# One call of the attention loop moved: the output projection issued after the last part of the first half's scores

## What was changed

The call `scores(i, 0, 3)`, the last 8 matmuls of the first half's scores, is issued ahead of `out_proj(i - 2)` instead of behind it. The wait for `vev` in turn 2 stays with the projection. No instruction is added or taken away, and every semaphore wait stays.

```diff
@@ -1152,11 +1152,11 @@
                 scores(i, 0, 2)
                 if i == 1:
                     mod_gate(2)
+                scores(i, 0, 3)
                 if i >= 2:
                     if i == 2:
                         e.wait_ge(sm["vev"], 16)
                     out_proj(i - 2)
-                scores(i, 0, 3)
                 if i >= 1:
                     if i == 1:
                         e.wait_ge(sm["gmx"], 1)
                     if i >= 2:
                         e.wait_ge(sm["x1v"], 2 * (i - 1))
                     values(i - 1, 0, 16)
```

## The computation

```python
mod = (silu(c) @ wmod).reshape(4, 6, 1, -1)
sa, ca, ga, sb, cb, gb = (mod[:, j] for j in range(6))
ga, gb = (sign(g) * max(abs(g), 0.25) for g in (ga, gb))
h = layernorm(x) * (1 + ca) + sa                  # x: (4, 4096, 1024)
k, q, v = h @ Wk.T, h @ Wq.T, h @ Wv.T
e = q @ (k @ Wa.T).T                              # no scale
x = x + ga * (softmax(e) @ (v @ Wb.T))
h = layernorm(x) * (1 + cb) + sb
# fq: weights rounded to 8 bits with one scale per tensor; A, B of rank 16
h = gelu(h @ fq(W_fc).T + b_fc + 2 * (h @ A_fc.T) @ B_fc.T)        # 4096 wide
x = x + gb * (h @ fq(W_proj).T + b_proj + 2 * (h @ A_proj.T) @ B_proj.T)
```

## The kernel as it stood

| what | before |
|---|---|
| median, 3 runs | 1447.05 us |
| profiled execution, slowest core | 1428.03 us, span 1426.4 us |
| spans of the 8 cores | 1409.2 to 1426.4 us |
| TensorE matmuls busy | 1255.5 us (88%) |
| VectorE, ScalarE, GpSimd busy | 583.0, 373.0, 208.6 us |
| chain that ended last: PE, DMA, DVE | 67%, 12%, 11% |
| ScalarE exponential of one half, L942 | 1968 ns mean, 16 of them |
| mean granted TensorE clock, slowest core | 0.947 |

### One profiled run, no edit

One profiled execution on the slowest core, in us unless ns is written; L12 is line 12 of the kernel. 1 busy time (PEld: TensorE's weight loads), 2 busy tenths in 40 slices (PEclk: granted clock), 3 DMA queues, 4 the chain that ended last, 5 costly groups with the idle time before them and its releaser, 6 DMA issues.

```text
span 1426.4 us, 17413 instructions; the slowest of 8 cores (1409.2 to 1426.4 us)
## 1 busy us (share of the span) xinstructions
PE 1255.5 (88%) x6408; PEld 584.9 (41%) x6408; DVE 583.0 (41%) x983; ACT 373.0 (26%) x466; POOL 208.6 (15%) x201
## 2 busy tenths in 40 slices
PE   5754865689999899999999997999899989998997
PEld 2323432234444444444444443344344434443443
DVE  1453552444777777754555554103300320131011
ACT  3331444210211122234445540340042014102400
POOL 0121666220000000011111110100200110020001
PEclk9885988799999999999999998999999999999999
DMA  8654454652666566668887869801300220020001
GB/s 288 227 150 166 133 164 129 205 178 74 219 220 206 182 229 221 207 204 260 229 262 284 294 225 282 289 1 60 119 0 0 89 89 1 15 104 30 0 30 59
DMA packets 70162, 218.37 MB, mean 153 GB/s; under 512 B 7840, under 2 KB 16032, under 8 KB 70080
## 3 DMA queue, kind: packets, MB, share of 16 engines
q1 hardware_dynamic: 56400, 170.99, 37.0%
q0 software_dynamic: 13680, 46.28, 9.3%
HBM read 179.49 MB, written 37.75 MB: 152 GB/s over the span
## 4 chain that ended last, share of the span: by engine, by line
PE 67%; DMA 12%; DVE 11%; issue 6%; POOL 2%; ACT 1%; SPq 1%; DVEq 0%; ACTq 0%; POOLq 0%
PE PS L985 31%; PE PS L1233 16%; PE PS L1272 16%; DMA ST<-wfcT_in 3%; DMA q_sc<-QS 3%; DVE BC L656 2%; DMA R<-wq_in 2%; PE PS L1099 1%; POOL VT L407 1%; DVE MA L504 1%; DVE amt L607 1%; DVE mcol L727 1%; DMA ST<-wpjT_in 1%; DMA ST<-wmod_in 1%; DVE R L771 1%
## 5 line engine op out<-in xcount | busy, mean ns | idle before, releaser
L985 PE MATMUL PS<-KF,QS 128*128 128x512 bf16 x1024 | 240.4, 387 | 14.7 <-DMA QS<-q_sc 8.2
L985 PE MATMUL PS<-VT,R 128*128 128x512 bf16 x1024 | 234.9, 387 | 4.6 <-DVE BC L517 3.7
L1233 PE MATMUL PS<-R,KF 128*128 128x512 bf16 x1024 | 226.6, 379 | 0.0
L1272 PE MATMUL PS<-VT,R 128*128 128x512 bf16 x1024 | 226.3, 379 | 0.0
L974 ACT ACTIVATE R<-PS,bfc,qsc 128x512 bf16<-128x512 f32 x128 | 99.3, 777 | 285.8 <-PE PS L1233 285.8
L985 PEld LDWEIGHTS PS<-KF,QS 128*128 128x128 bf16 x1024 | 99.9, 100 | 130.7 <-issue 24.9
L985 PEld LDWEIGHTS PS<-VT,R 128*128 128x128 bf16 x1024 | 101.1, 99 | 127.1 <-issue 13.3
L1272 PEld LDWEIGHTS PS<-VT,R 128*128 128x128 bf16 x1024 | 99.5, 98 | 119.5 <-issue 1.7
L1233 PEld LDWEIGHTS PS<-R,KF 128*128 128x128 bf16 x1024 | 97.6, 98 | 120.5 <-issue 7.2
L985 PE MATMUL PS<-R,BC 128*128 128x512 bf16 (+1 forms) x416 | 101.3, 400 | 22.1 <-DVE R L771 13.4
L985 PE MATMUL PS<-R 128*128 128x512 bf16 x384 | 95.1, 404 | 12.4 <-ACT QS L859 9.2
(11 more groups left out here) (128 smaller groups left out, 1149.0 us busy)
## 6 DMA issues: line engine op xcount, KB each, us to landing
ST<-wfcT_in SPq DMA_DIRECT2D x46, 512.0 KB, 7.7
ST<-wpjT_in SPq DMA_DIRECT2D x42, 512.0 KB, 6.5
ST<-wmod_in SPq DMA_DIRECT2D x28, 512.0 KB, 5.7
R<-wpjT_in SPq DMA_DIRECT2D x22, 512.0 KB, 5.2
R<-wmod_in SPq DMA_DIRECT2D x20, 512.0 KB, 6.2
R<-wfcT_in SPq DMA_DIRECT2D x18, 512.0 KB, 8.0
ST<-x_in SPq DMA_DIRECT2D x17, 512.0 KB, 5.2
XR<-x_in POOLq DMA_DIRECT2D x16, 512.0 KB, 6.1
```

The costliest lines, as they stand in the source:

```text
L985: return e.matmul(out=out, lhsT=lhsT, rhs=rhs, start=(k == 0), stop=(k == n - 1))
L1233: i_ = e.matmul(out=bank(oc % 8), lhsT=KF[:, o:o + 128], rhs=h2(tb)[:, ic * 512:(ic + 1) * 512], start=False, stop=(ic == 7))
L1272: e.matmul(out=bank(BO + vc), lhsT=hid(hc)[:, tt * 128:(tt + 1) * 128], rhs=VT[:, o:o + 512], start=(hc == 0), stop=False)
```

## A guess before measuring

The prediction took TensorE to bound the kernel where the change acts: 13.2 us of added waits against about 5.6 removed, net about 7.5, less 1 to 2 absorbed, leaves 6 us. It forecast 1453 us, between 1441 and 1464 us.

## Measured

Run time went up by 0.75%.

The changed kernel is slower by 0.75%: the ratio to the kernel before is 1.0075, with a 95% interval of 1.0053 to 1.0097. Some runs were disturbed and are left out of the ratio. The profiled execution took 1446.5 us, with a span of 1444.7 us on the slowest core (core 1) and 1420.5 to 1444.7 us over the cores.

What follows compares the result with a forecast made beforehand.

Steps and rivals of the forecast that it cites:

- That TensorE bounds the kernel where the change acts: Attention loop: TensorE's matmuls follow each other almost without a gap and VectorE waits for it, so only TensorE's waits are summed.
- The removed wait for the heads: Projection in the loop: its wait for the evicted heads, about 5.6 us of 8.1 us, goes away.
- The added wait of the values for the two additions: Values' matmuls after the projection: they wait 0.94 us for banks 4 and 5, 13.2 us over fourteen turns.
- the prediction's two terms: TensorE's waits in the loop: about 5.6 us removed for the heads, 13.2 us added for the values.
- That the middle turns absorb 1 to 2 us: Some middle turns, which wait for VectorE later on anyway, may absorb 1 to 2 us of the net 7.5 us.
- VectorE's maximum comes about 1.5 us later: First half of a loop turn: its maximum moves about 1.5 us later with the additions, the exponential behind it too.
- The room before the second half's scores: Between the exponential's end and the second half's scores: about 0.7 us of room is left, so no new wait.
- The 1475 us: Case that the room before the second half's scores is used up in each turn: about 1475 us, no separate chance given.
- The sum: Whole kernel: net about 7.5 us added, 6 us after what the middle turns absorb, giving 1453 us.

## Looking back

### Why the prediction was right in its range and wrong in its main cause

**The main cause.** In turns 2 to 4 and 9 to 11 of the 16, where TensorE waited for VectorE's rescaling of the first half on every core already before the change, a chain that goes back and forth between the two engines sets the length of the turn: TensorE transposes the heads, VectorE evicts them, TensorE projects them, VectorE adds the result, takes the maximum, works on its weights, takes the second maximum and rescales, and TensorE waits for the rescaling to go on. The change put 8 matmuls of scores into that chain, between the eviction and the projection. VectorE's wait for the projection went from 2.14 to 3.51 us in turn 4, and the turn went from 36.21 to 37.59 us with all engines as busy as before (core 3). Of the 14.6 us that the loop grew by on the mean of the cores of the two profiles, 11.1 lie in these six turns. With the changed order in the six alone the kernel took 1.0048 times the time of before, in the other eight alone 1.0030; these two can't be told apart by their intervals, so that the six carry more rests on the lengths of the turns. Three runs show that it is VectorE's lateness. With the projection in PSUM banks of its own, so that the values waited for no addition, the kernel stayed at 1.0094 times the time of before. With VectorE's maximum moved into its wait for the projection, and the values waiting as long as in the changed kernel, it went to 0.9979 (0.9953 to 1.0004). With the old order and only two more VectorE instructions per turn it went to 1.0053.

**That TensorE bounds the kernel where the change acts.** True for turns 6 to 8 and in the main for the late ones (12 to 15), and said of all. The turns that it was read from were one of 6 to 8 and a late one. In turn 4 before the change TensorE was busy 35.39 of 36.21 us and VectorE 27.50, and still VectorE's part of the chain ended last: TensorE waited 0.63 us for the rescaling, 1.25 after the change. Where the maximum of the first half stood in VectorE's order, behind the additions, it waited with them though its scores were done. The Trainium skill, "PSUM — Partial Sum Buffer", section "Engine vs sequencer instructions", says that VectorE's queue is strict FIFO. The trace agrees: VectorE idled 3.51 us ahead of the additions, and once the maximum was placed ahead of them it began within that wait, after 1.79 us. The Trainium skill, "Perfetto Trace Analysis", section "Identifying the Most-Contended Engine", takes the engine with the highest occupancy as the most contended and says to optimize it first, but wants TensorE's headroom judged by other measures than its busy matmuls, among them the busy share of its weight loads. In turn 4 that warning counts: TensorE's matmuls were busy 35.39 us and its weight loads 17.94, VectorE 27.50. It was VectorE that, made later by 1.2 us a turn in the old order, lengthened turns 3 and 4 by 1.1 us each.

**The removed wait for the heads.** Forecast at 5.6 us in the loop; the waits for them fell from 9.8 to 2.7 us on the mean of the cores from 300 to 1000 us. Right in kind, a little too small: the rows that it was read from began at 450 us and left out turns 2 to 4.

**The added wait of the values for the two additions.** Forecast at 0.94 us in each of 14 turns from the tail, where the same order already stood, and measured at 0.94 or 0.95 in each on the slowest core. As a wait it was exact. As a cost it was only real where TensorE had no later wait: turn 7 went from 34.49 to 34.07 us, which is the removed 1.37 less the added 0.95, and to 33.31 us when the bank wait was taken away. In turns 12 to 15 TensorE's waits changed, on the mean of the cores, by 3.8 us more for the additions, 1.5 less for the heads and 1.1 more for the rescaling, and the turns grew by 3.1: there the prediction's two terms were most of it. In turn 4 the removal of the bank wait gave nothing.

**That the middle turns absorb 1 to 2 us.** This step failed, and with the wrong sign. The prediction took their wait for VectorE's rescaling as slack, into which TensorE's new wait would fall. That wait means that VectorE is the later one, and the change delayed it by 1.37 us a turn. The prediction had seen that VectorE's maximum comes about 1.5 us later, but followed it only to the exponential and not on to the rescaling. In place of 1 to 2 us less, the wait for the rescaling grew by 6.0 us, from 6.6 to 12.6 on the mean of the cores. Turns 9 to 11 grew by 6.8 us on the mean of the cores, turns 2 to 4 by 4.3.

**The room before the second half's scores.** Forecast at about 0.7 us; in a late turn of the changed kernel the exponential ended at 780.65 us (778.68 + 1.97) and the scores that need its banks began at 781.64. No new wait arose there. The 1475 us that the prediction gave for the case that this room is used up has no working in it, and no run bears on it.

**The sum.** About 6 us were forecast, and the ratio stands for 10.8 us (0.0075 of 1435.9). The 1453 us lie near the measured 1447.55 partly by luck: the sum was put on a median of three runs that was 11 us above that of twenty; on 1435.9 it would have given 1442. In the prediction's own terms the traces give 13.3 us added, 7.1 removed and 6.0 more for the rescaling, about 12 us; the forecast had 13.2, 5.6 and 1 to 2 less.

**What stays open.** Three turns at 1.37 us make 4.1, and turns 9 to 11 grew by 6.8. VectorE's waits in these turns account for it, on the mean of the cores: ahead of the two additions, for the projection or the residual rows, they went from 9.6 to 13.6 us, for TensorE's transposes from 14.2 to 15.9, and for the loads of weights and of their scales from 21.5 to 22.7. So the later projection alone makes 4.0 us, and the loads little more than 1. The traces don't show why the waits for transposes and loads grew, and no run tried it. The length of these three turns differs much between cores, from 103 to 121 us over the profiles, so the last 2 us may also be chance. The 2.1 us by which turn 5 grew were not taken apart either.

### What to carry to other kernels

A wait of the busiest engine is not slack to fill if the engine it waits for is the one that the change delays. Follow the chain across both engines for one turn of each kind, and ask of each instruction moved whether it now stands between two links. Where an in-order engine idles for one input, look in its list for work that is ready and stands behind it: here a maximum of 2.3 us fitted into that wait of 3.51 us, and the slowest core was again as early as before the change (ratio 0.9979, 0.9953 to 1.0004).

### What the runs showed of the hardware that was not expected

The cores go in pairs (0 and 1, 2 and 3, and so on), and one of each pair ends later: in 70 of the 72 pairs of 18 runs of the changed kernel one core lay above the run's median core and the other below, in 94 of the 112 pairs of 28 runs of the kernel before. In the changed kernel the later ones ended at 1440.6 us on the mean and the earlier at 1423.8, against 1427.7 and 1414.4 in the kernel before. With VectorE's maximum moved ahead of its additions it was 1425.3 and 1416.5 over 10 runs. There the mean of all cores was that of before (1420.9 and 1421.0), and the slowest core, which is what counts, was 3 us earlier (1429.2 and 1432.2). Why one of a pair is late was not tried.
